# Last attention: one of each head's two halves turned by a transposing transfer, minima kept apart, eight buffers of counts

**Trace summary.** The page is one execution under the profiler, slowest core; times in us unless marked ns, Lnnn a source line. Parts: engine busy times, 40 slices in busy tenths (PEclk is TensorE's granted clock), DMA queues, the critical chain, the costliest instruction groups (busy, mean ns, idle before and its releaser), DMA issues. The chain is left out here.

```text
span 2771.3 us, 52221 instructions
## 1 busy us (share of the span) xinstructions
PE 2384.0 (86%) x19970; PEld 1670.0 (60%) x19970; DVE 1848.9 (67%) x4516; ACT 1650.5 (60%) x3007; POOL 581.3 (21%) x658
## 2 busy tenths in 40 slices
PE   6978999998999978689798768888888888799999
PEld 4745676676566644467466645666665666566666
DVE  6847767764434279676575778999999999733321
ACT  4545657665333257444343459999999999722222
POOL 2214343331222123322232040000000000012111
PEclk9989999999999999899999999999999999999999
DMA  3120000000200020210101331000000000000000
GB/s 144 44 85 8 9 8 20 6 7 5 94 27 12 22 97 31 77 36 23 44 29 36 96 94 73 9 17 9 17 9 25 9 17 10 24 8 23 20 4 12
DMA packets 58951, 92.91 MB, mean 34 GB/s; under 512 B 5441, under 2 KB 54609, under 8 KB 57681
## 3 DMA queue, kind: packets, MB, share of 16 engines
q1 hardware_dynamic: 58704, 89.57, 9.6%
HBM read 66.48 MB, written 23.07 MB: 32 GB/s over the span
## 5 line engine op out<-in xcount | busy, mean ns | idle before, releaser
L2685 ACT ACTIVATE attend_ex<-arena,attend_mx 128x2048 uint16<-128x2048 f32 x256 | 535.3, 2091 | 1.6 <-PE psum L2776 1.0
L2776 PE MATMUL psum<-ident_b,attend_ex 128*128 128x128 bf16 x4096 | 316.9, 220 | 128.5 <-ACT attend_ex L2685 123.9
L2711 DVE CUSTOM_DVE_ANT_0 arena<-psum,attend_zero,attend_mx 128x1024 f32<-128x1024 f32 x256 | 343.7, 1342 | 57.4 <-PE psum L2767 43.8
L1510 PE MATMUL psum<-arena,moe_tokT 128*128 128x512 f32 (+2 forms) x896 | 361.6, 548 | 3.1 <-DVE moe_h L1397 3.0
L2711 DVE CUSTOM_DVE_ANT_0 arena<-psum,attend_zero,queries_step 128x1024 f32<-128x1024 f32 x256 | 327.5, 1279 | 6.3 <-PE psum L2767 6.3
L2776 PEld LDWEIGHTS psum<-ident_b,attend_ex 128*128 128x128 bf16 x4096 | 234.0, 98 | 152.4 <-ACT attend_ex L2685 151.2
L2767 PE MATMUL psum<-keys_turned,queries_ahead 96*128 96x512 bf16 x1024 | 310.0, 384 | 4.0 <-DVE attend_mx L2711 2.0
L2690 ACT COPY attend_pw<-psum 128x512 f32<-128x512 f32 x480 | 278.0, 667 | 1.0 <-PE psum L2776 1.0
L2786 PEld LDWEIGHTS psum<-values,attend_pw 128*128 128x128 f16 x4096 | 176.0, 96 | 141.9 <-issue 24.5
L1510 PEld LDWEIGHTS psum<-arena,moe_tokT 128*128 128x128 f32 x896 | 166.3, 192 | 139.3 <-issue 120.9
L1397 DVE TENSOR_TENSOR moe_h<-moe_sg,psum 128x512 f32<-128x512 f32 (+1 forms) x112 | 69.9, 625 | 266.3 <-PE psum L1510 259.4
(11 more groups left out here) (453 smaller groups left out, 4660.8 us busy)
## 6 DMA issues: line engine op xcount, KB each, us to landing
residual<-stored_rows SPq DMA_DIRECT2D x48, 128.0 KB, 1.7
queries_turned<-queries_rows SPq DMA_DIRECT2D x16, 384.0 KB, 3.1
queries_ahead<-queries_turned SPq DMA_DIRECT2D x16, 384.0 KB, 3.3
arena<-in_moe SPq DMA_DIRECT2D x1, 5704.0 KB, 18.2
arena<-in_gqa SPq DMA_DIRECT2D x1, 5440.0 KB, 17.6
arena<-in_moe SPq DMA_DIRECT2D x1, 4360.0 KB, 13.9
xatt_ct<-in_ctx_T SPq DMA_DIRECT2D x32, 128.0 KB, 2.3
residual<-stored_rows SPq DMA_DIRECT2D x16, 256.0 KB, 2.1
```

What stands on the lines that cost most here:

```text
L1510: last = nc.tensor.matmul(bank[:, q % 2, 0:size], tokT[:, i % 2, j, ic], wt[:, ic, at:at + size], start=ic == 0, stop=ic == DC - 1)
L2685: nc.scalar.activation(ex[:, u % 4:u % 4 + 2], kept[:, u % KR:u % KR + 2], ACT.Exp, bias=mx[:, t % 2, h, 2:3], accum_out=sums[:, t % 2, h: ...
L2711: nc.vector.tensor_tensor_reduce(kept[:, u % KR], S[:, u % 2], zero[:].to_broadcast([P, UK]), steps[:, 0, t, h:h + 1], best[:, 0:1] if hal ...
L2776: last = nc.tensor.transpose(TP[:, u % TR, c], counts[u % 4][:, c * P:(c + 1) * P], k["ident_b"][:])
```

**Timings so far.**

| | before |
|---|---|
| time, median of 3 runs | 2766.62 us (2766.49 to 2766.64) |
| time of the profiled execution | 2773.17 us |
| its span | 2771.3 us |
| mean granted TensorE clock | 0.97 |
| PE busy | 2384.0 us (86%) |
| DVE busy | 1848.9 us (67%) |
| ACT busy | 1650.5 us (60%) |
| POOL busy | 581.3 us (21%) |

**Reference program.**

```python
q, k = _fq_sym(q * scale, axis=-1), _fq_sym(k, axis=-1)   # 8-bit counts times a step
v = _fq_sym(v, axis=2)
attn = jnp.einsum('bhqd,bhkd->bhqk', q, k)                # 2048 x 2048 per head
attn = jax.nn.softmax(attn.astype(jnp.float32), axis=-1)
attn = _fq_unsigned(attn, axis=-1)      # round(p / (max p / 255)) * (max p / 255)
out = jnp.einsum('bhqk,bhkd->bqhd' , attn, v)
```

**Patch.** In attend3 the odd unit of a head is no longer turned by PE and copied by ACT or DVE: a transposing transfer, issued by SP, takes it from the buffer of counts to the buffer of turned counts. This holds for the 246 odd units from 17 to 507; the other odd units, and all even ones, are turned by PE and copied by ACT. DVE copies nothing any more. There are eight buffers of counts and eight of turned counts (before four of each), two PSUM banks for the turning (before three), and PE's attend lies six units behind the turning (before two). DVE multiplies by the negative step and takes a minimum of each half, neither depending on the other; POOL takes the smaller of the two and adds the constant; the exponential has scale -1. PE makes one more product per unit into a free PSUM bank, which nothing reads. The row scaling of a tile comes four units later on DVE. In the earlier stages, gqa makes its tables after its first norms and not ahead of them, xatt2 moves one addition on POOL, and qkv3 writes the queries' step once and not twice.

```diff
+            def tables():
+                for m, name in enumerate(("qn", "kn")):
+                    wn = w(name)
+                    nc.vector.tensor_tensor(rot[:, 2 * m, 0:half], cos, wn[:, 0:half], ALU.mult)
+                    nc.vector.tensor_tensor(rot[:, 2 * m, half:], cos, wn[:, half:], ALU.mult)
+                    nc.vector.scalar_tensor_tensor(rot[:, 2 * m + 1, 0:half], sin, -1.0, wn[:, half:], ALU.mult, ALU.mult)
+                    last = nc.vector.tensor_tensor(rot[:, 2 * m + 1, half:], sin, wn[:, 0:half], ALU.mult)
+                last.then_inc(s["tables"], 1)
 
...
                 at(scale, i + 3)
+                if i == -2:
+                    tables()
                 at(rope, i + 2)
...
             def keep(t):
+                pool.wait_ge(s["normed"], t + 1)
...
             for i in range(-6, B):
                 at(rms, i + 2)
                 at(squares, i + 3)
+                at(keep, i + 5)
                 at(rstd, i + 6)
-                at(keep, i + 6)
...
-                nc.vector.tensor_scalar(steps[:, 0, t], step[:, 0:NH], HD ** -0.5, None, ALU.mult).then_inc(s["q_step"], 1)
-                nc.vector.tensor_scalar(steps[:, 1, t], step[:, 0:NH], HD ** -0.5, -1.0, ALU.mult, ALU.mult).then_inc(s["n_step"], 1)
+                nc.vector.tensor_scalar(steps[:, t], step[:, 0:NH], HD ** -0.5, -1.0, ALU.mult, ALU.mult).then_inc(s["n_step"], 1)
...
-    KR, TR, DR = 8, 3, 16
+    KR, TR, ER = 8, 2, 8
+    LAG = 6
+    EVERY = 1
...
-            zeroed scores kept bias exped turned by_act by_dve
+            zeroed scores kept bias exped turned evacuated landed0 landed1 landed2 landed3
...
-        TPW = k["psum"][:, 4:7, :]
+        TPW = k["psum"][:, 4:4 + TR, :]
         TP = TPW.rearrange("p r c -> p (r c)").bitcast(BF16).rearrange("p (r c m) -> p r c m", r=TR, m=P)
+        IDLE = k["psum"][:, 6]
...
-        ex = sb("ex", [P, 4, UK], U16)
-        pw = sb("pw", [P, 4, UK // 2])
+        ex = sb("ex", [P, ER, UK], U16)
+        pw = sb("pw", [P, ER, UK // 2])
         o = k["y"][:, hand["side"], 0:2 * D].rearrange("p (r d) -> p r d", r=2)
-        counts = [ex[:, r].bitcast(BF16) for r in range(4)]
-        pT = [pw[:, r].bitcast(F16).rearrange("p (c m) -> p c m", m=P) for r in range(4)]
+        counts = [ex[:, r].bitcast(BF16) for r in range(ER)]
...
-        def on_dve(u):
-            return u % DR == DR - 1
-
-        def evacuated(eng, u):
-            eng.wait_ge(s["by_dve"], (u + 1) // DR) if on_dve(u) else eng.wait_ge(s["by_act"], u + 1 - (u + 1) // DR)
+
+        def by_dma(u):
+            return u % 2 == 1 and u // 2 % EVERY == EVERY - 1 and 2 * ER <= u < NU - 4
+
+        turned_ahead = [sum(not by_dma(v) for v in range(u)) for u in range(NU)]
+        landed_ahead = [sum(by_dma(v) for v in range(u % ER, u, ER)) for u in range(NU)]
+
+        def counts_read(eng, u):
+            eng.wait_ge(s[f"landed{u // 2 % 4}"], (landed_ahead[u] + 1) * 16) if by_dma(u) else eng.wait_ge(s["turned"], turned_ahead[u] + 1)
+
+        def turned_kept(eng, u):
+            eng.wait_ge(s[f"landed{u // 2 % 4}"], (landed_ahead[u] + 1) * 16) if by_dma(u) else eng.wait_ge(s["evacuated"], turned_ahead[u] + 1)
...
+            def turn(u):
+                sp.wait_ge(s["exped"], u + 1)
+                if u >= ER:
+                    sp.wait_ge(s["attended"], u - ER + 1)
+                sp.dma_start_transpose(out=pT[u % ER], in_=ex[:, u % ER].bitcast(F16)).then_inc(s[f"landed{u // 2 % 4}"], 16)
+
...
-            for t in range(B):
-                if t + 2 < B:
+            for u in range(NU + LAG + 10):
+                t, at = u // UN, u % UN
+                if u < NU and by_dma(u):
+                    turn(u)
+                if at == UN - 1 and t + 2 < B:
                     load(t + 2)
-                store(t)
-                if t == 8:
-                    sp.wait_ge(s["o_stored0"], 16)
-                    sp.wait_ge(s["o_stored1"], 16)
-                    hand_on(sp, k, hand)
+                if t and at == LAG + 9:
+                    store(t - 1)
+                    if t == 9:
+                        sp.wait_ge(s["o_stored0"], 16)
+                        sp.wait_ge(s["o_stored1"], 16)
+                        hand_on(sp, k, hand)
...
-                nc.gpsimd.tensor_scalar(mx[:, t % 2, h, 2:3], mx[:, t % 2, h, 1:2], -1.0, LN255, ALU.mult, ALU.add).then_inc(s["bias"], 1)
+                nc.gpsimd.tensor_scalar(mx[:, t % 2, h, 2:3], mx[:, t % 2, h, 0:1], mx[:, t % 2, h, 1:2], LN255, ALU.min, ALU.add).then_inc(s["bias"], 1)
...
-                if n >= 2:
-                    act.wait_ge(s["turned"], u - 2)
-                nc.scalar.activation(ex[:, u % 4:u % 4 + 2], kept[:, u % KR:u % KR + 2], ACT.Exp, bias=mx[:, t % 2, h, 2:3],
+                if u >= ER:
+                    counts_read(act, u - ER)
+                    counts_read(act, u - ER + 1)
+                nc.scalar.activation(ex[:, u % ER:u % ER + 2], kept[:, u % KR:u % KR + 2], ACT.Exp, bias=mx[:, t % 2, h, 2:3], scale=-1.0,
                                      accum_out=sums[:, t % 2, h:h + 1]).then_inc(s["exped"], 2)
 
             def evacuate(u):
-                act.wait_ge(s["turned"], u + 1)
-                nc.scalar.copy(pw[:, u % 4], TPW[:, u % TR]).then_inc(s["by_act"], 1)
+                act.wait_ge(s["turned"], turned_ahead[u] + 1)
+                nc.scalar.copy(pw[:, u % ER], TPW[:, turned_ahead[u] % TR]).then_inc(s["evacuated"], 1)
...
-                    if u >= 0 and not on_dve(u):
+                    if u >= 0 and not by_dma(u):
...
-                if half:
-                    dve.wait_ge(s["kept"], u)
                 if u >= KR:
                     dve.wait_ge(s["exped"], u - KR + 1)
-                nc.vector.tensor_tensor_reduce(kept[:, u % KR], S[:, u % 2], zero[:].to_broadcast([P, UK]), steps[:, 0, t, h:h + 1], best[:, 0:1] if half else -3.0e38,
-                                               ALU.add, ALU.max, best[:, half:half + 1]).then_inc(s["kept"], 1)
-
-            def evacuate(u):
-                dve.wait_ge(s["turned"], u + 1)
-                nc.vector.tensor_copy(pw[:, u % 4], TPW[:, u % TR]).then_inc(s["by_dve"], 1)
+                nc.vector.tensor_tensor_reduce(kept[:, u % KR], S[:, u % 2], zero[:].to_broadcast([P, UK]), steps[:, t, h:h + 1], 3.0e38,
+                                               ALU.add, ALU.min, best[:, half:half + 1]).then_inc(s["kept"], 1)
...
-            for u in range(NU + 5):
+            for u in range(NU):
                 t, at = u // UN, u % UN
-                if u < NU:
-                    maximum(u)
-                if u >= 5 and on_dve(u - 5):
-                    evacuate(u - 5)
-                if t and u < NU:
-                    if at == 4:
+                maximum(u)
+                if t:
+                    if at == LAG + 2:
                         row_steps(t - 1)
-                    if at == 6:
+                    if at == LAG + 4:
                         scale_rows(t - 1)
-                    if at == 7:
+                    if at == LAG + 5:
                         scale_columns(t - 1)
...
+                rank = turned_ahead[u]
                 pe.wait_ge(s["exped"], u + 1)
-                if u >= TR:
-                    evacuated(pe, u - TR)
+                if rank >= TR:
+                    pe.wait_ge(s["evacuated"], rank - TR + 1)
                 for c in range(UC):
-                    last = nc.tensor.transpose(TP[:, u % TR, c], counts[u % 4][:, c * P:(c + 1) * P], k["ident_b"][:])
+                    last = nc.tensor.transpose(TP[:, rank % TR, c], counts[u % ER][:, c * P:(c + 1) * P], k["ident_b"][:])
                 last.then_inc(s["turned"], 1)
+
+
+            def keep_clock():
+                for c in range(1):
+                    nc.tensor.matmul(IDLE, k["ident_b"][0:W3], KT[:, c:c + 4, 0], start=True, stop=True)
 
             def attend(u):
                 t, h = u // UN, u % UN // 2
-                evacuated(pe, u)
+                turned_kept(pe, u)
                 if t and u % UN == 0:
                     pe.wait_ge(s["scaled"], t)
                 for c in range(UC):
                     kc = (u % 2) * UC + c
-                    last = nc.tensor.matmul(O[:, h * HD:(h + 1) * HD], pT[u % 4][:, c], V[:, kc, h * HD:(h + 1) * HD],
+                    last = nc.tensor.matmul(O[:, h * HD:(h + 1) * HD], pT[u % ER][:, c], V[:, kc, h * HD:(h + 1) * HD],
                                             start=kc == 0, stop=kc == B - 1)
                 last.then_inc(s["attended"], 1)
 
             for u in range(5):
                 score(u)
-            for u in range(NU + 2):
-                if u < NU:
+            for u in range(NU + LAG):
+                if u < NU and not by_dma(u):
                     turn(u)
                 if u + 5 < NU:
                     score(u + 5)
-                if u >= 2:
-                    attend(u - 2)
+                if u >= LAG:
```

(23 more changed lines are left out.)

**Outcome.** Change in run time: -3.4%.

| | before | after |
|---|---|---|
| time, median | 2766.63 us (4 runs) | 2673.9 us (2669.46 to 2674.75, 4 runs) |
| ratio after to before | | 0.966, 95% interval 0.9644 to 0.9677 |
| span of the profiled execution | 2771.3 us | 2667.7 us |
| first to last start of the exponential | 1662.9 to 2404.4: 741.5 us | 1647.3 to 2301.6: 654.3 us |
| start of the last attention | 1657.6 us | 1642.2 us |

The kernel is 92.7 us faster. In the two profiles 87.2 us of the difference lie in the last attention, and 15.4 us ahead of it. The latter are partly chance: the profiled execution before was 6.5 us over its median (2773.17), the one after 4.4 us under it (2669.46).

A forecast was written before the change was run, and what follows sets the result against it. DVE was to limit the last attention by a little, ACT nearly level: 630 us for heads plus 20 for tiles plus 25 lost between engines, about 675 instead of 749.4, so 75 less: 2692 us, range 2664 to 2745.

The forecast's parts named there:

- ACT as limit, one copy fewer in each of 246 heads, some 110 us less work: Last attention: ACT sets the pace; 246 heads at 2.46 us and 10 at 2.94 make 635 us, against 743.
- DVE: 2.46 us for two back-to-back maxima, so 630 us and 20 for the tiles, and DVE the limit by a little: Last attention: 256 heads need DVE 630 us, row steps and scalings 20 more; at 650 us DVE becomes the limit.
- 25 us lost between two evenly loaded engines: Last attention: ACT and DVE, with only two PSUM buffers of scores between PE and DVE, lose 25 us to each other.
- PE is no limit: Last attention: PE loses the turning of half the units and gains one short unread product for each unit.
- The transfer lands in time: Last attention: six units of lag and eight buffers give a transfer about 7 us; a plain 384 KB one takes 3.3.
- The rival: Transposing transfers served singly at 3.3 us: 841 us replaces 749, about 2858 us total; no separate chance, slower overall 0.14.
- The moves in the earlier stages count as nothing: Stages ahead of the last attention: the moves there were counted as no gain.

**Why the prediction of 2692 us was right in its main line, and where it missed.**

**The main cause.** In the last attention ACT set the pace with 2.94 us a head, of which each copy of a turned unit out of PSUM takes 0.48 us. The transposing transfer takes one copy per head from it. With every unit turned by PE and copied by ACT, and all else of the attention's new form kept (but the unread product, whose PSUM bank went back to the turning), the kernel took 2770.5 us, as long as before. But the transfer alone can't pay in full: DVE stands next in line, and with the halves' minima chained (the second half's goes on from the result of the first, as the maximum did before), it needs 2.69 us a head and the kernel took 2721.1 us. Only with both is the time from one head's exponential to the next 2.50 us. So of the 97 us between 2770.5 and 2673.9, 49 come with the transfer (and the unread product beside it) while the minima are chained, and 47 more once the minima are separate; without the transfer the separate minima gave next to nothing.

**ACT as limit, one copy fewer in each of 246 heads, some 110 us less work.** Right in the main. DVE had made 32 of the odd units' copies before, so ACT went from 480 copies to 266, 214 fewer and not 246: 214 x 0.48 = 103 us. Its busy time in the stage fell by 95 us.

**DVE: 2.46 us for two back-to-back maxima, so 630 us and 20 for the tiles, and DVE the limit by a little.** This is the step that failed, by luck with a small effect. The two maxima that I timed were the second half of one head and the first half of the next; the wait of a head's second half for its first lay outside them. The profile before shows it right behind: there a whole head takes DVE 2.69 us, from 2111.17 to 2113.86, with 0.22 us between the accumulator's read at 2110.95 and the next start.

```profile
2110.95 0.08 DVE L2711 DVE_READ_ACCUMULATOR2_ANT attend_mx<- 128x1 f32 x1
2111.17 1.34 DVE L2711 CUSTOM_DVE_ANT_0 arena<-psum,attend_zero,attend_mx 128x1024 f32<-128x1024 f32 x1
...
2112.44 1.28 DVE L2711 CUSTOM_DVE_ANT_0 arena<-psum,attend_zero,queries_step 128x1024 f32<-128x1024 f32 x1
...
2113.86 1.34 DVE L2711 CUSTOM_DVE_ANT_0 arena<-psum,attend_zero,attend_mx 128x1024 f32<-128x1024 f32 x1
```

A chained head costs 2.69 us, a separate one 2.41 us when scores are there. I thus passed over the change's separate minima, which took that wait away and are worth 47 us here. Had they not been in the change, the same sum would have said 2692 and the kernel would have taken 2721. As they were in it, the term was 13 us too large: 256 x 2.41 = 617 us and not 630, and with 20 for the tiles 637, level with ACT's 635. DVE didn't become the limit of the steady heads: with the scores put ahead of the turning the pitch was ACT's own 2.46 us.

**25 us lost between two evenly loaded engines.** Near in size, wrong in its place. A loop through all the engines, with the turning in it, costs 0.04 us a head over ACT's own 2.46, 10 us in all, and 0.82 us at each of 15 changes of tile, 12 us; the stage's start and end take some 9 us (663 us against 654.3 between the exponentials), where before they took 8. With the same two PSUM buffers, but the scores ahead of the turning, 18 us of this were gone. By the exponentials the stage shrank by 87.2 us, where I had 75; the 12 us between them are about what the DVE term had too much.

**PE is no limit.** Right of its busy time (602 of 663 us, and idle before the turnings), but its order counts: the turning stands ahead of the scores in the loop. With the scores put first the kernel took 2654.0 us, 20 us less. The unread product, 0.38 us a unit, pays for itself: without it the kernel took 2683.0 us, 9 us more, as the granted clock in the stage's 100 us stretches fell from 1.00 to between 0.91 and 0.97, which means that TensorE ran part of the time at 1.2 and not 2.4 GHz.

**The transfer lands in time.** Right. It lands in 3.1 us (median), so that two, at times three, are under way at once and one every 2.5 us is kept up. The rival, transfers served one by one at 3.3 us, would have given 2858 us. The lag of six units left room to spare: with a lag of two the kernel took 2674.2 us. Fewer than eight buffers weren't tried with the transfer.

**The moves in the earlier stages count as nothing.** Wrong: alone they gave 9.4 us (2758.9 against 2768.3 us). On POOL in the stage xatt2 an addition of 0.73 us stood between two powers of a chain that every tile waits for; moving it ahead of both shortened that stage from 195.2 to 189.5 us. The tables took 1.2 us ahead of the first norms of the stage gqa, and no longer stand there. The rest of the 9.4 us isn't placed; the interval of that run is 7 to 15 us.

The two parts make 87.2 + 9.4 = 96.6 us, inside what the interval of the ratio allows (89 to 98 us).

**What to carry to other kernels.**

When work is taken from the limiting engine, price the next one with all its waits, over a whole period from a unit to the same unit of the next round; a pair read from the wrong phase leaves out the wait that then limits. Two changes can be worth more together than one by one: here the first engine's copies alone gave half, the second engine's wait alone next to nothing, and it had to go with the copies. After such a change look for the loop that now touches everywhere, and ask which instruction stands in it only by its place in an engine's order: an addition on POOL and a turning on PE cost 6 and 20 us for that alone.

**What the runs showed of the hardware.**

A transposing transfer inside SBUF costs the DMA engines far more per byte than plain ones. In the last attention they were busy 0.67 of the time at 121 GB/s, while the same core's plain transfers of weights and tiles ran at 323 GB/s at a share of 0.84 (around the start of the stage, before the change):

```profile
1655.00:1667.00 12.00, 6.51 (x36) 2.70 (x35) 6.46 (x11) 6.92 (x9) 0.48 (x3) 0.71 0.84 323
```

The 246 transfers of 256 KB brought 260,000 packets, about 1,050 each, so some 250 bytes a packet. From 2000 to 2100 us the share was 0.69; with the 0.05 of the plain traffic in that part of the stage before the change taken off, a transfer takes about 0.64 x 2.5 = 1.6 us of all 16 engines, by this estimate. Turning both units of each head this way would then need 3.2 us a head, more than the 2.46 us of ACT. That wasn't tried. Whether the small packets or the turning itself make the cost wasn't separated. The Trainium skill, in "Advanced Engine Details and Errata", section "X-Bar Transpose (TRN2)", expects 350 to 400 GB/s, about 90% of a copy. This trace doesn't agree: 256 KB in 1.6 us of all engines is about 160 GB/s.

DVE's wait for the result of its own last instruction cost 0.22 us between the accumulator's read and the next start (2002.13 to 2002.35 in the kernel with chained minima, 2110.95 to 2111.17 in the kernel before).

The busy share of PE doesn't tell the granted clock. With every unit turned by PE, the stretch from 2000 to 2100 us had 79% busy at a clock of 1.00, with 1,224 matmuls (the row below, columns as in the windows views above); without the unread product but with the transfers it had 79% at 0.95, with 1,073.

```profile
2000.00:2100.00 100.00, 78.81 (x1224) 59.12 (x1221) 86.41 (x145) 100.00 (x137) 10.01 (x34) 1.00 0.06 18
```

The Trainium skill, in "TensorE: Matmul & The Clock Gate", section "The HAM clock gate", has the throttled state as the default, which activity releases; the fall without the unread products is in line with that. What in the activity made the difference between these two kernels of equal busy share stays open.
